# A fused embedding, attention and routed-FFN kernel: another order of the work inside a step

### What does this kernel compute?

```python
h = tok_embed(x)                                        # (16, 512, 256), 4 tables of widths 256/64/16/4
# h = h + attn(layernorm(h)):
    qk = silu(x @ Wqk.T + bqk); v = silu(x @ Wv.T + bv)
    quad_q, lin_q, quad_k, lin_k = rope(qk * gamma + beta)
    attn = relu(quad_q @ quad_k.T / 64 + bias) ** 2      # inside groups of 64
    quad_out = attn @ v
    lin_out = lin_q @ (lin_k.T @ v / n)
    out = layernorm((silu(x @ Wg.T + bg) * (quad_out + lin_out)) @ Wo.T + bo)
# h = h + ffn(layernorm(h)):
    scores = y @ w_router
    top_scores, top_idx = top_k(scores, 256)
    processed = gelu(y[top_idx] @ W1 + b1) @ W2 + b2
    out = y.at[top_idx].add(sigmoid(top_scores) * processed)
```

### Which lines change?

The order of the calls changes on three engines. The values computed are the same. VectorE does both ropes first, then results and router products, the splits for the key-value products, and only between the outputs the counts, ranks, picks and put. ScalarE makes the scaled heads of the second rope before y. TensorE makes the score row after the key-value products, the rank row after the second output, and the selection right before the first FFN product, after the third output. Score row and rank row move from PSUM bank 4 to bank 5, and the waits that guard the banks move with them. The new wait on the scores in take_quad is for the shared junk buffer.

```diff
 # ScalarE
                 v_hi(b, (0, 1))
+                scale_heads(b, 1)
                 if not first:
                     make_y(b - 1, 0)
                     make_y(b - 1, 1)
-                scale_heads(b, 1)
...
-                if not first:
-                    take_ys(b - 1)
                 gated_hi(b, 0)
...
                     router_tanh(b - 1)
+                if more:
+                    rows_hi(b + 1, 3)
+                gated_hi(b, 2)
+                if not first:
+                    take_ys(b - 1)
                     gelu(b - 1, 0)
                     gelu(b - 1, 1)
                 if more:
-                    rows_hi(b + 1, 3)
-                gated_hi(b, 2)
+                    take_h(b + 1, 1)
                 if not first:
                     gelu(b - 1, 2)
-                if more and not first:
-                    take_h(b + 1, 1)
                 gated_hi(b, 3)
...
 # VectorE: take_rank_row and count_higher read ps[:, 5, ...] instead of ps[:, 4, ...]
             def take_quad(b):
                 after(ve, "quad_ps", b)
+                after(ve, "score", b - 1)
...
                 rope(b, 0)
+                rope(b, 1)
...
                 if not first:
                     scores(b - 1, 0)
                     scores(b - 1, 1)
-                rope(b, 1)
-                if not first:
-                    count_higher(b - 1, (0, 1, 2))
                 take_lk(b)
-                if not first:
-                    count_higher(b - 1, (3,))
-                    make_rank(b - 1)
-                if more:
-                    rows_lo(b + 1, 0)
-                if not first:
-                    make_pick(b - 1)
                 take_quad(b)
                 split_lq(b)
+                if more:
+                    rows_lo(b + 1, 0)
                 split_kv(b)
+                if not first:
+                    after(ve, "attn", b)
+                    count_higher(b - 1, (0, 1))
                 if more:
                     rows_lo(b + 1, 1)
-                if not first:
-                    take_rank_row(b - 1)
-                if not first:
-                    take_ys(b - 1)
                 take_out(b, 0)
+                if not first:
+                    count_higher(b - 1, (2, 3))
+                    make_rank(b - 1)
                 if more:
                     rows_lo(b + 1, 2)
                 take_out(b, 1)
+                if not first:
+                    make_pick(b - 1)
                 if more:
                     h_stats(b + 1, 0)
                 if not first:
                     make_weight(b - 1)
-                    split_hidden(b - 1, (0, 1))
+                    take_rank_row(b - 1)
                 if more:
                     rows_lo(b + 1, 3)
                 take_out(b, 2)
                 if not first:
+                    take_ys(b - 1)
+                    split_hidden(b - 1, (0, 1))
+                if more:
+                    h_stats(b + 1, 1)
+                if not first:
                     split_hidden(b - 1, (2,))
...
 # TensorE: rank_row and score_row write ps[:, 5, ...]
             def ff1(b, g):
                 if g == 0:
+                    after(pe, "put", b)
...
             def outs(b, e):
-                if e == 1:
-                    after(pe, "put", b - 1)
...
             def score_row(b):
                 after(pe, "score", b)
-                after(pe, "t2", b)
+                after(pe, "res", b - 1)
...
                 gates(b, 1)
-                if not first:
-                    score_row(b - 1)
                 gates(b, 2)
                 quad(b)
                 gates(b, 3)
                 if more:
                     rows_T(b + 1, 0)
                 kvs(b)
                 if not first:
-                    rank_row(b - 1)
+                    score_row(b - 1)
                 if more:
                     embed_mm(b + 1, 0)
                     rows_T(b + 1, 1)
-                if not first:
-                    select(b - 1)
                 outs(b, 0)
                 if more:
                     embed_mm(b + 1, 1)
                     rows_T(b + 1, 2)
                 outs(b, 1)
-                if not first:
-                    ff1(b - 1, 0)
+                if not first:
+                    rank_row(b - 1)
                 if more:
                     embed_mm(b + 1, 2)
                     rows_T(b + 1, 3)
                 outs(b, 2)
+                if not first:
+                    select(b - 1)
+                    ff1(b - 1, 0)
+                if more:
+                    embed_mm(b + 1, 3)
                 if not first:
                     ff1(b - 1, 1)
-                if more and not first:
-                    embed_mm(b + 1, 3)
                 outs(b, 3)
```

More of the change, by code:

```diff
@@ L608, in step @@
                     router_tanh(b - 1)
-                    gelu(b - 1, 0)
-                    gelu(b - 1, 1)
                 if more:
@@ L614, in step @@
                 if not first:
+                    take_ys(b - 1)
+                    gelu(b - 1, 0)
+                    gelu(b - 1, 1)
+                if more:
+                    take_h(b + 1, 1)
+                if not first:
                     gelu(b - 1, 2)
-                if more and not first:
-                    take_h(b + 1, 1)
                 gated_hi(b, 3)
-                if first:
-                    take_h(b + 1, 1)
                 if first:
@@ L746, in take_rank_row @@
                 for k in range(2):
-                    done(ve.tensor_scalar(put[:, k, :], ps[:, 4, :], slot_of[:, k:k + 1], None, ALU.is_equal), "put")
+                    done(ve.tensor_scalar(put[:, k, :], ps[:, 5, :], slot_of[:, k:k + 1], None, ALU.is_equal), "put")
             def take_ys(b):
@@ L837, in count_higher @@
                     s = score[:, t:t + 1]
-                    from_t = ps[:, 4, P * t:SEQ]
+                    from_t = ps[:, 5, P * t:SEQ]
                     room = [junk8[:, SEQ * i:SEQ * i + SEQ] for i in (t % 2, 2 + t % 2)]
@@ L844, in count_higher @@
                     if t:
-                        done(ve.tensor_scalar(room[0][:, 0:P * t], ps[:, 4, 0:P * t], s, 0.0, ALU.is_ge, ALU.add,
+                        done(ve.tensor_scalar(room[0][:, 0:P * t], ps[:, 5, 0:P * t], s, 0.0, ALU.is_ge, ALU.add,
                                               accum_out=counts[:, t, 1:2]), "count")
-                    done(ve.scalar_tensor_tensor(room[1][:, 0:P], ps[:, 4, tok(t)], s, before, ALU.is_equal,
+                    done(ve.scalar_tensor_tensor(room[1][:, 0:P], ps[:, 5, tok(t)], s, before, ALU.is_equal,
                                                  ALU.mult, accum_out=counts[:, t, 2:3]), "count")
@@ L911, in step @@
                     split_lo("o", w_o, raw_o)
+                    for c in range(DC):
+                        split_half_lo("w1", c, both(w_1, lambda x: x[:, c:c + 1, :]), raw_1[c])
                 if not first and not second:
@@ L916, in step @@
                     scores(b - 1, 1)
-                rope(b, 1)
-                if first:
-                    for c in range(DC):
-                        split_half_lo("w1", c, both(w_1, lambda x: x[:, c:c + 1, :]), raw_1[c])
-                if not first:
-                    count_higher(b - 1, (0, 1, 2))
                 take_lk(b)
-                if not first:
-                    count_higher(b - 1, (3,))
-                    make_rank(b - 1)
+                take_quad(b)
+                split_lq(b)
                 if more:
                     rows_lo(b + 1, 0)
+                split_kv(b)
                 if not first:
-                    make_pick(b - 1)
-                take_quad(b)
-                split_lq(b)
-                split_kv(b)
+                    after(ve, "attn", b)
+                    count_higher(b - 1, (0, 1))
                 if more:
                     rows_lo(b + 1, 1)
+                take_out(b, 0)
                 if not first:
-                    take_rank_row(b - 1)
-                if not first:
-                    take_ys(b - 1)
-                take_out(b, 0)
+                    count_higher(b - 1, (2, 3))
+                    make_rank(b - 1)
                 if more:
@@ L952, in step @@
                 if not first:
+                    take_ys(b - 1)
[3 more added lines that the diff above has]
+                if not first:
                     split_hidden(b - 1, (2,))
-                if more and not first:
-                    h_stats(b + 1, 1)
                 take_out(b, 3)
-                if first:
-                    h_stats(b + 1, 1)
                 if first:
@@ L1077, in rank_row @@
                 for t in range(TILES):
-                    m = pe.transpose(ps[:, 4, tok(t)], rank[:, t:t + 1].to_broadcast([P, P]), ident)
+                    m = pe.transpose(ps[:, 5, tok(t)], rank[:, t:t + 1].to_broadcast([P, P]), ident)
                 done(m, "rrow_ps")
@@ L1182, in score_row @@
```

(16 more changed lines are left out.)

### Where does the old version spend its time?

How to read it: one execution, slowest core, us unless ns; L and a number is a source line. 1 busy time by engine, 2 the same in 40 slices (tenths; PEclk the granted TensorE clock), 3 DMA queues, 4 the chain that set the end, 5 groups by cost and what they waited for, 6 DMA issues and landing times.

```text
span 979.8 us, 18278 instructions
## 1 busy us (share of the span) xinstructions
PE 881.6 (90%) x5800; PEld 788.0 (80%) x5800; DVE 742.9 (76%) x1924; ACT 598.8 (61%) x1127; POOL 376.9 (38%) x349
## 2 busy tenths in 40 slices
PE   4778998989899898989989899998989989898947
PEld 4467896969789796979979697897979879797846
DVE  2687869697886969687686978869597786869772
ACT  1656666576757557575756667566566756657523
POOL 2336336170624426071442706235171532607130
PEclk9799999999999999998989899898989989899979
DMA  6111010010201001010100101010010101002000
GB/s 207 32 44 29 1 30 22 9 43 0 50 0 28 21 17 33 0 50 0 28 21 13 37 0 50 0 28 21 0 50 0 50 0 28 21 0 51 1 22 22
DMA packets 13854, 26.00 MB, mean 27 GB/s; under 512 B 1861, under 2 KB 10373, under 8 KB 13832
## 3 DMA queue, kind: packets, MB, share of 16 engines
q0 software_dynamic: 3264, 11.84, 5.7%
q1 hardware_dynamic: 10568, 13.88, 4.2%
HBM read 17.30 MB, written 8.42 MB: 26 GB/s over the span
## 4 chain that ended last, share of the span: by engine, by line
PE 60%; DVE 26%; issue 7%; ACT 3%; DVEq 1%; DMA 1%; POOL 1%; ACTq 0%; POOLq 0%
PE ps L236 10%; PE ps L237 10%; PE ps L238 10%; PE ps L1113 9%; PE ps L1167 6%; DVE scaled L735 4%; PE ps L1164 3%; DVE stats L697 3%; PE ps L1089 3%; DVE heads L737 2%; DVE junk L830 2%; DVE ob L769 2%; PE ps L1021 2%; PE ps L1136 2%; DVE heads L733 2%
## 5 line engine op out<-in xcount | busy, mean ns | idle before, releaser
L333 POOL TENSOR_TENSOR rstd<-arg,neg_half 128x4 f32<-128x4 f32 x48 | 51.4, 1072 | 332.1 <-DVE arg L708 332.1
L354 POOL TENSOR_TENSOR v_or_gated_lo<-v,v_or_gated_hi 128x512 fp32r<-128x512 f32 x64 | 101.7, 1608 | 11.3 <-ACT v_or_gated_hi L522 11.3
L527 ACT ACTIVATE v_or_gated_hi<-gate 128x512 fp32r<-128x512 f32 x64 | 40.4, 632 | 104.3 <-DVE gate L798 104.3
L756 DVE TENSOR_TENSOR hid_lo<-act,hid_hi 128x256 fp32r<-128x256 f32 x128 | 54.4, 434 | 59.2 <-ACT hid_hi L510 54.7
L506 ACT ACTIVATE act<-ps,early 128x256 f32<-128x256 f32 x128 | 59.2, 463 | 52.6 <-PE ps L238 52.5
L800 DVE TENSOR_TENSOR v_or_gated_lo<-gate,v_or_gated_hi 128x512 fp32r<-128x512 f32 x64 | 44.3, 692 | 44.7 <-ACT v_or_gated_hi L527 44.7
L324 POOL DMA_INDIRECT rows<-in_table,ids_now x68 | 69.6, 1024 | 19.0 <-issue 18.2
L236 PE MATMUL ps<-ys_hi,w_hi 128*128 128x256 f32 x256 | 74.7, 292 | 0.9 <-DVE ys_lo L751 0.9
L1113 PE MATMUL ps<-w_hi,hid_hi 128*128 128x256 f32 x256 | 74.6, 291 | 0.1
L236 PE MATMUL ps<-w_o_hi,v_or_gated_hi 128*128 128x256 f32 x256 | 73.0, 285 | 0.0
L237 PE MATMUL ps<-w_o_hi,v_or_gated_lo 128*128 128x256 f32 x256 | 72.9, 285 | 0.0
(11 more groups left out here) (180 smaller groups left out, 3127.9 us busy)
## 6 DMA issues: line engine op xcount, KB each, us to landing
out<-ob SPq DMA_DIRECT2D x16, 512.0 KB, 2.9
rows<-in_table,ids_now POOLq DMA_INDIRECT x68, 3.8
base<-in_w_w SPq DMA_DIRECT2D x2, 512.0 KB, 7.7
y<-in_w_w SPq DMA_DIRECT2D x2, 512.0 KB, 8.3
late<-in_late SPq DMA_DIRECT2D x1, 704.0 KB
v<-in_w_v SPq DMA_DIRECT2D x1, 512.0 KB, 3.5
v<-in_w_g SPq DMA_DIRECT2D x1, 512.0 KB, 6.3
ob<-in_w_o SPq DMA_DIRECT2D x1, 512.0 KB, 11.0
```

The lines of the kernel that those rows point to most:

```text
L333: done(pool.tensor_tensor(rstd[i][:, :], arg[i][:, :], neg_half[:, :], ALU.pow), f"rstd{i}")
L354: done(pool.tensor_tensor(v_split[1][:, t, :], v[:, t, :], f32(v_split[0][:, t, :]), ALU.subtract), "v_lo")
L756: done(ve.tensor_tensor(hid[1][:, f % RING, :], act[:, f % 2, :], f32(hid[0][:, f % RING, :]), ALU.subtract), "hid_lo")
```

### How fast was the old version?

| | |
|---|---|
| time, 3 runs | 976.47, 981.5, 981.55 us, median 981.5 |
| profiled execution, span | 979.8 us |
| TensorE matmul busy | 881.6 us (90%) |
| VectorE busy | 742.9 us (76%) |
| ScalarE busy | 598.8 us (61%) |
| GpSimd busy | 376.9 us (38%) |
| chain that ended last | TensorE 60%, VectorE 26%, issue 7%, ScalarE 3% |

### What was expected?

TensorE, busy 90% of the span, was taken to set the time; waits of 7 to 8 us replacing 6.6, plus 1 to 2 us of lower clock, made about +1.5 us in 14 steps, near +20 us: 1000 us, range 945 to 1040.

### Did it help?

New time over old: 1.103, so slower.

The changed kernel took 1085.9 us (median of 4 runs, 1082.9 to 1086.8), the kernel before on the same chip 981.5 us: ratio 1.103, 95% interval 1.099 to 1.107. That is 104 us slower; 1000 us were predicted.

The account below looks back on a forecast made before the run.

Parts of the forecast that it names:

- Step 1: On TensorE, the waits for the second rope (2.5 us in the step read) and router scores (0.8 us) go.
- Step 2: TensorE waits 7 to 8 us a step anew: 2 for the rank, 2 smaller before it, 3 behind the selection.
- Step 3: Clock 0.50 after rope wait goes, saving about 3.3 us a step; lower clock behind new waits costs 1 to 2.

### Why was the prediction right in direction and wrong in size?

It said slower, by about 20 us (1000 us, range 945 to 1040). The kernel became 104 us slower, 1085.9 us. That there would be new waits, and where, was seen; the sum of what they replace was wrong.

**The main cause: the ranking chain moved onto TensorE's path.** Scores are counted into ranks, ranks make a row, picks, the selection, the copy of the selected rows and then the first FFN product. Before, VectorE counted beside the gates, and between the selection and the FFN product TensorE had two outputs, an embedding product and a row transposition to do; it waited for nothing of this chain in a step. After, VectorE counts between the outputs, TensorE waits 1.5 us for the rank in a middle step, and the FFN product stands directly behind the selection and waits 3.2 us for a copy that VectorE reaches after the put comparison, a row split and an output. Two tests tie time to this. Moving only the FFN product behind the fourth output brought the changed kernel from 1085.9 to 1047.7 us, 38 us. Cutting each count to its first 4 columns in that kernel brought it to 1020.7 us, about 24 us more by the ratios to the kernel before (1.065 and 1.040), while the same cut in the kernel before changed nothing (ratio 0.998, interval 0.995 to 1.002). Together that is some 62 us of the 104. With the early ropes taken back and these moves kept, the kernel took 1126.3 us, so the loss is not from the ropes.

**Step 1, the waits that go: right.** The prediction said that the wait for the second rope (37.0 us in all) and for the scores in the step would go; both did. With the later moves in place the early ropes are worth 40 us (1126.3 us without them, 1085.9 with them); alone they only moved the wait to the scores, and the kernel took 1000.3 us. A step measured from its first rope shows the gain and its loss:

| us from the first rope to | before | after |
|---|---|---|
| first embedding product | 20.5 | 17.8 |
| end of third output and first FFN product, both done | 32.4 | 37.3 |
| first rope of the next step | 58.0 | 64.2 |

Up to the first embedding product the change gains 2.7 us; between there and the end of the first FFN product it loses 7.6. About half a microsecond of both is the rank row, which moved from the first stretch into the second.

**Step 2, the new waits: right.** It said 2 us for the rank, 2 us of small waits before it and 3 us behind the selection, 7 to 8 us a step. In a middle step they were 1.5 for the rank, 2.4 + 0.6 + 0.2 + 0.2 = 3.4 for the low half of the embedding rows (row split), the gates and lk (an operand of the key-value products), and 3.2 for the copy: 8.1 us. (For the last it set 5.8 us of VectorE work against 2.0 us of selection; that is 3.8, where it wrote 3.)

**Step 3, the clock: the term that failed.** The prediction booked 3.3 us a step as saved, because the stretch at granted clock 0.50 behind the rope wait would vanish, and put 1 to 2 us back: a gain of about 1.8 us. There was none. Over the 14 middle steps TensorE worked 68 us at clock 0.50 before and 81 us after (summed over stretches of 0.5 us), 4.9 and 5.8 us a step; half of that is lost, 2.4 and 2.9 us, so that the clock cost 0.4 us a step more. The term was wrong on both sides. First, the step that was read has one of the longest low stretches. The rope wait of 2.5 us stands in both of these stretches of the kernel before, each as long as a step, and the first went at full clock throughout (length, busy by engine, granted clock, DMA):

```profile
219.20:276.53 57.33, 53.70 (x375) 48.50 (x374) 46.45 (x120) 38.73 (x75) 23.35 (x22) 1.00 0.09 21
448.49:505.81 57.32, 53.99 (x358) 48.60 (x357) 44.42 (x115) 36.54 (x69) 23.01 (x21) 0.94 0.08 21
```

Second, the low stretch came back behind the new waits: in the step read behind the wait for the copy, 575.4 to 581.2 us, and in the step before it once behind the wait for the row split and once behind that for the copy (clock 0.66 from 495 to 500 and from 512 to 517 us). So the sum should have set the new waits of 8.1 us against the old ones of 3.3 us alone: +4.8 us a step, of the 6.8 measured. The Trainium skill, "TensorE: Matmul & The Clock Gate", section "HAM oscillation — how this bites in real kernels", describes a kernel whose matmuls start throttled after each of its waits for a DMA. This trace agrees for the 3.2 us wait in the step read, with clock 0.50 behind it, and not for the 2.4 us wait in the same step, behind which the clock stayed at 1.00.

The sum also falls short of its own terms: 7 to 8 us in place of 6.6, and 1 to 2 us more, is 1.4 to 3.4 us a step and not about 1.5; the middle, 2.4 us, gives 34 us in 14 steps.

**Step 4, what the sum left out.** The 14 middle steps as a whole, before and after (length, busy time of TensorE, its weight loads, VectorE, ScalarE and GpSimd, granted clock, DMA):

```profile
104.56:907.07 802.51, 754.76 (x5056) 680.73 (x5055) 630.44 (x1627) 517.62 (x980) 322.09 (x295) 0.96 0.09 21
107.50:1005.52 898.02, 780.20 (x5051) 695.18 (x5051) 635.42 (x1625) 516.42 (x981) 314.38 (x296) 0.95 0.08 19
```

TensorE is idle 8.4 us a step against 3.4, 5.0 more, and busy 55.7 us against 53.9, 1.8 more. The clock accounts for 0.4 of the 1.8; the other 1.4 us a step was in no term, and its cause stays open.

**What moving one more item showed.** Putting VectorE's first row split back to where it stood before, far ahead, did not take its wait away: the wait went to the next product, which needs the low half of the key-value sums (kv split), and grew, and the kernel took 1111.8 us against 1085.9. So the wait is not that one call's place. What holds up this part of VectorE's list is partly on other engines. In the step read of the changed kernel:

```profile
552.38 0.69 ACT L487 ACTIVATE gate<-ps,early 128x512 f32<-128x512 f32 x1 [1.76 <-POOL base L348]
...
553.38 0.42 DVE L772 TENSOR_TENSOR lk<-ps,lk 128x256 fp32r<-128x256 f32 x1 [1.68 <-ACT lk L515]
...
554.61 1.86 DVE L787 SCALAR_TENSOR_TENSOR attnT<-junk 64x256 f32<-64x256 f32 x2
556.66 1.48 DVE L739 TENSOR_TENSOR lq_hi_lo<-heads,lq_hi_hi 64x512 fp32r<-64x512 f32 x1 [0.19 <-ACT lq_hi_lo L533]
558.17 0.56 DVE L710 TENSOR_TENSOR rowsT_lo<-ps,rowsT_hi 128x384 fp32r<-128x384 f32 x1
```

and of the kernel before:

```profile
506.40 0.87 DVE L788 SCALAR_TENSOR_TENSOR attnT<-junk 64x256 f32<-64x256 f32 x2
507.30 0.69 DVE L741 TENSOR_TENSOR lq_hi_lo<-heads,lq_hi_hi 64x512 fp32r<-64x512 f32 x1
```

VectorE stands idle 1.68 us for ScalarE, which had itself waited 1.76 us for GpSimd's base (an addition that reads the buffer which that gate overwrites); base needs the results, and these now come behind both ropes. Then the squares and the lq split take 3.34 us instead of 1.56. Both stand ahead of the row split for which TensorE waits 2.4 us, and neither is part of the ranking chain. No run takes them apart.

**What stays open.** With the FFN product moved and the counts short, 40 us remain against the kernel before with short counts (1020.7 and 980.5 us). TensorE waits 46.6 us for row splits there, against 3.0 us; how much of the 40 us that is was not isolated.

### What carries over to other kernels?

When a reorder removes a wait, follow the freed engine to the next thing it needs: here TensorE came to its first embedding product 2.7 us sooner and gave back 7.6 us by the end of the first FFN product. Between a producer and its consumer on the same engine, leave as much independent work as the other engine needs for all that it has queued ahead of the link, not only for the link itself. Here the low clock that stood behind the old wait came back behind the new ones, so book the clock on both sides of such a sum, and take it from all steps, not from one: in this kernel the same 2.5 us wait was followed by a long low stretch in one step and by none in another.

### What did the runs show of the hardware?

Two small VectorE instructions with both inputs in SBUF (the attention squares, 64x256) took 0.87 us for the pair beside an idle GpSimd. Beside a GpSimd that worked without a gap they took 1.86 us in the changed kernel and 3.80 us with the row split moved ahead. The lq split behind them, with both inputs in SBUF too, took 0.69 us before and 1.48 us in the changed kernel. The Trainium skill, "SBUF — State Buffer", section "Who interferes with whom", says that a VectorE instruction with two SBUF inputs contends with a GpSimd instruction that reads SBUF, and calls the port pair that the two share an exclusive lock. The durations agree with such a contention; no run here changes GpSimd's work alone, so that it is the cause is not shown.

In this kernel a small shift of VectorE's work against GpSimd's thus cost more than the work moved: the split moved ahead takes 0.56 us, and the squares and the lq split behind it grew together by 1.15 us (from 1.86 + 1.48 to 3.80 + 0.69).
